# One engine fewer in the last barrier of the feed-forward tail

### What does this kernel compute?

```python
x = L0_attn_x                       # (8, 2048, 1024), one batch element per core
xn = _layernorm(x, axis=-1)
x = x + attn(xn, Wq, Wk, Wv, Wa, ba, Wo, gamma, beta) + ffn(xn, ...)
# ffn, D_IN 1024, D_HID 4096, _tlin(x, w, s) = einsum('bsi,oi->bso', x, w) * s:
h = silu(_tlin(x, w1_w, w1_s)) * _tlin(x, w2_w, w2_s)
h = gelu(_tlin(h, h1_w, h1_s))
h = gelu(_tlin(h, h2_w, h2_s))
return _tlin(h, w3_w, w3_s)
```

### Which lines change?

In `_ffn_tail`, the barrier behind the w3 stage is taken over TensorE, VectorE and ScalarE, no longer over GpSimd too. It is passed once in each half.

```diff
         b.h2_done = [b.tok("pe"), b.tok("ac"), b.tok("ve")]
         h_stage(w3_d, NHC, h_sb, None, NDC, s3c, "w3")
-        b.barrier()
+        b.barrier(engs=("tensor", "vector", "scalar"))
     return store_toks
```

### Where does the old version spend its time?

The page is one execution under the profiler, slowest core; times in us unless marked ns, Lnnn a source line. Parts: engine busy times, 40 slices in busy tenths (PEclk is TensorE's granted clock), DMA queues, the critical chain, the costliest instruction groups (busy, mean ns, idle before and its releaser), DMA issues.

```text
span 3093.2 us, 32687 instructions; the slowest of 8 cores (3081.7 to 3093.2 us)
## 1 busy us (share of the span) xinstructions
PE 2712.9 (88%) x13024; PEld 1247.6 (40%) x13024; DVE 396.8 (13%) x809; ACT 448.9 (15%) x776; POOL 170.2 (6%) x339
## 2 busy tenths in 40 slices
PE   1599756899999999999927996559999999999998
PEld 1244223344444444444413443224444444444443
DVE  3322245000000000000143223440000000000000
ACT  2211332000010000010022113311000100000100
POOL 0011000000000000000001110000000000000000
PEclk9999866999999999999968997669999999999999
DMA  5244210444443544444433541124444444444443
GB/s 110 45 78 76 48 28 15 83 80 76 75 82 55 96 72 79 79 72 84 97 119 62 79 78 28 28 40 84 71 79 79 72 82 70 81 75 75 82 82 82
DMA packets 72085, 222.39 MB, mean 72 GB/s; under 512 B 25856, under 2 KB 25856, under 8 KB 53504
## 3 DMA queue, kind: packets, MB, share of 16 engines
q0 software_dynamic: 44928, 195.06, 36.4%
q1 hardware_dynamic: 27008, 25.25, 2.8%
HBM read 406.93 MB, written 8.39 MB: 134 GB/s over the span
## 4 chain that ended last, share of the span: by engine, by line
PE 85%; DVE 6%; DMA 3%; issue 2%; ACT 2%; SPq 0%; DVEq 0%; ACTq 0%; POOL 0%; POOLq 0%
PE ph_h L829 64%; PE pu_h L443 14%; PE pa_h L536 3%; PE pa_h L790 1%; DMA acc_h<-xf 1%; DVE xn_h L394 1%; DMA hw_h<-h1t 1%; DVE acc_h L401 1%; DVE pm_q_h L684 1%; DVE pm_q_h L682 1%; DVE cinvp_s_h L642 1%; DMA w_s_h<-wa 1%; DVE Sbf L759 0%; DMA xin_h<-x 0%; DVE Sbf L755 0%
## 5 line engine op out<-in xcount | busy, mean ns | idle before, releaser
L829 PE MATMUL ph_h<-hbuf_h,hw_h 128*128 128x512 bf16 x5120 | 1109.6, 380 | 25.8 <-DMA hw_h<-h1t 23.7
L829 PE MATMUL ph_h<-g_h,hw_h 128*128 128x512 bf16 x4096 | 884.4, 379 | 2.2 <-ACT g_h L837 2.2
L829 PEld LDWEIGHTS ph_h<-hbuf_h,hw_h 128*128 128x128 bf16 x5120 | 501.6, 98 | 633.8 <-issue 32.9
L829 PEld LDWEIGHTS ph_h<-g_h,hw_h 128*128 128x128 bf16 x4096 | 400.6, 98 | 485.9 <-issue 3.1
L443 PE MATMUL pu_h<-xn_h,wub_h 128*128 128x512 bf16 x2048 | 446.5, 381 | 36.4 <-DMA wub_h<-w2t 36.4
L443 PEld LDWEIGHTS pu_h<-xn_h,wub_h 128*128 128x128 bf16 x2048 | 201.2, 98 | 281.2 <-issue 42.4
L843 DVE SCALAR_TENSOR_TENSOR acc_h<-ph_h,s3c,acc_h 128x512 f32<-128x512 f32 x32 | 24.0, 751 | 1997.8 <-PE ph_h L829 1997.8
L837 ACT ACTIVATE hbuf_h<-ph_h,hs2c 128x512 bf16<-128x512 f32 x128 | 88.0, 688 | 798.5 <-PE ph_h L829 798.5
L837 ACT ACTIVATE g_h<-ph_h,hs1c 128x512 bf16<-128x512 f32 x128 | 88.0, 687 | 781.2 <-PE ph_h L829 781.2
L459 DVE SCALAR_TENSOR_TENSOR hbuf_h<-pu_h,s2c,silu_h 128x512 bf16<-128x512 f32 x128 | 96.1, 751 | 372.0 <-ACT silu_h L454 365.3
L363 PE MATMUL pT_xn_h<-ident_b,xn_tile_h 128*128 128x128 bf16 x128 | 16.2, 307 | 145.1 <-DVE ln_tile_h L347 108.9
(11 more groups left out here) (90 smaller groups left out, 769.7 us busy)
## 6 DMA issues: line engine op xcount, KB each, us to landing
hw_h<-h1t POOLq DMA_DIRECT2D x64, 1024.0 KB, 8.2
hw_h<-h2t POOLq DMA_DIRECT2D x64, 1024.0 KB, 8.2
wub_h<-w1t POOLq DMA_DIRECT2D x64, 256.0 KB, 3.9
wub_h<-w2t POOLq DMA_DIRECT2D x64, 256.0 KB, 4.7
hw_h<-w3t POOLq DMA_DIRECT2D x16, 1024.0 KB, 9.1
xin_h<-x SPq DMA_DIRECT2D x16, 512.0 KB, 5.3
acc_h<-xf SPq DMA_DIRECT2D x16, 512.0 KB, 7.8
out<-acc_h SPq DMA_DIRECT2D x16, 512.0 KB, 8.8
```

The source lines that it names most:

```text
L829: e.matmul(bank[:, :], lhs, rhs, start=st, stop=sp))
```

### What were the times without the change?

| what | value |
|---|---|
| two timed runs | 3094.03 and 3388.41 us (median 3241.22) |
| profiled execution | 3094.81 us |
| its span, slowest core (6) | 3093.2 us |
| spans of the 8 cores | 3081.7 to 3093.2 us |
| TensorE busy | 2712.9 us (88%) |
| GpSimd busy | 170.2 us (6%) |
| chain that ended last: TensorE | 85% of the span |

### Faster or slower?

The edit hardly moved the run time (-0.16%).

The changed kernel takes 3090.76 us at the median, the kernel before on the same chip 3095.91 us. The ratio of the runs is 0.9984, with a 95% interval of 0.9978 to 0.999.

A forecast was written before the change was run, and what follows sets the result against it. The prediction took the kernel to be bound by TensorE, with 85% of the chain of waits. Its sum was 3094.0 minus 0.0, so 3094 us, 80% within 3080 to 3122 us.

The forecast's parts named there:

- The forecast of no change within 2%: Whole kernel: time stays within 2% of the kernel before, chance 0.96; faster or slower by over 2%, 0.02 each.
- the term of 0.0 us: Whole kernel: removing at most three GpSimd waits in each half, behind w3, was claimed to save 0.0 us.
- At the boundary between the halves nothing moves: Between the halves: GpSimd's first w1 and w2 loads still go out at 1643.67 us, after the layer norm's last addition.
- The other engines lose no wait: All engines but GpSimd: nothing removed, since their wait for GpSimd's count, which moves only in setup, was already left out.
- GpSimd may finish some 40 us earlier, which moves nothing: Program end: GpSimd's last instruction is at 3043.20 us, the chain ends on VectorE at 3084.22 us; gain claimed: nothing.
- the sum of 3094.0 minus 0.0: Whole kernel: 3094.0 us less a gain of 0.0 us, giving a forecast of 3094 us.
- The way to a slower time: Second half's start: GpSimd's shorter program shifts instruction fetches, delaying exposed first loads by 9 us, for 3103 us.

### Why was the prediction right, and where its sum was wrong?

**The forecast of no change within 2% held.** It was 3094 us in a range of 3080 to 3122 us; measured were 3090.76 us, and a ratio to the kernel before of 0.9984 (0.9978 to 0.999). A range 42 us wide can't tell a change of 0 us from one of 5 us, so its being met doesn't speak for the term of 0.0 us, which was wrong.

**At the boundary between the halves nothing moves: right.** The reason given was that GpSimd has nothing to do between the barrier behind w3 and the one behind the layer norm, and that the second asks for later counts of the same engines. In the trace of the changed kernel, GpSimd is idle for 128.39 us before its first w1 load, released by the same addition of the layer norm as before (125.99 us before). With the three-engine barrier in the first half alone the kernel took 3095.8 us, ratio 0.9998 (0.9988 to 1.0009).

**The other engines lose no wait: right.** The prediction said that only waits in GpSimd's program go, at most three in each half. The working instructions of all five engines stand in the same order as before, apart from the missing records of matmuls; GpSimd has six semaphore waits fewer, 568 instead of 574, and each of the other engines has as many as before.

**"GpSimd may finish some 40 us earlier, which moves nothing": wrong.** This is the step that failed, and the sum of 3094.0 minus 0.0 with it: the prediction let the last store alone end the program and put GpSimd's earlier finish at nothing. The term is 5.2 us. At the close of the program each engine's queue has one DRAIN instruction and then meets the others. The main cause of the measured gain is that GpSimd's drain, 7.906 us long in the kernel before, no longer starts behind the last barrier. Before, it started when VectorE's last sum was done (3085.1 us) and ended at 3093.0 us, 5.2 us after SyncE had seen the last store land and had drained (3087.8 us); the program closes when the later of the two is done. After, it starts at 3043.8 us, behind GpSimd's last load, and ends at 3056.7 us, so that the store alone sets the end. From the end of VectorE's last sum to the end of the span it was 8.2 to 8.3 us on the eight cores before, and is 3.0 to 3.1 us after.

**What shows it.** The three-engine barrier in the second half alone gave 3090.8 us and the same 3.0 to 3.1 us. With GpSimd made to wait for VectorE's last sum but one, the drain still took 7.906 us, but began 6.0 us before the last sum started and was done about 1.7 us before SyncE had seen the store land, and the time stayed low, at 3091.4 us, ratio 0.9984 (0.9974 to 0.9994). With GpSimd made to wait for the landing of the last store, the drain took 7.906 us once more, and the end came 11.0 us behind the last sum on every core, with a median time of 3098.3 us against 3095.9 us of the kernel before. That ratio alone, 1.0005 (0.9996 to 1.0015), is not clear of the noise; the stretch behind the last sum is. So the end is the later of two: the store seen to land, about 2.8 us after the end of the last sum, and the start of GpSimd's drain plus 7.9 us.

**How it could have been seen.** The prediction put a store behind the last sum and gave it no time. The page's median landing of a store, 8.8 us, seems to fill the 8.2 us from the last sum to the end of the span, but it is no price for this store. In the second half of the kernel before, the first five stores, each issued within 1 us of a weight load of 1024 KB, took 8.8 to 9.2 us, and the three behind the last weight load took 2.6 us each. The trace of the kernel before also had the 5.4 us wait of SyncE's queue at line 157, in the view of waits with SyncE chosen. The chain that ended last stops at VectorE's last sum (3084.22 us, 0.75 us) and leaves 8.2 us of a span of 3093.2 us without a name. A remainder like that is to be looked into.

**The way to a slower time**, later landing of the first weights of the second half, did not come about: the landing took 5.69 us instead of 4.54 us on the slowest core, where the prediction priced this way at 9 us, and over the eight cores 4.6 to 5.7 us instead of 4.5 to 5.4 us; and from GpSimd's first w1 load to its first attention load the median of the eight cores was 232.4 us after and 231.9 us before, a difference smaller than their spread.

### What carries over to other kernels?

Removing an engine from a barrier changed nothing here where the next wait of that engine is a later one, but behind the last barrier there is no next wait, and what an engine does to close the program comes into the open. Here GpSimd needed 7.9 us to drain and the last store was seen to land 2.8 us after the end of the last sum, so GpSimd should be let go at least 5 us before the end of the last computation: leave it out of the last barrier, and give it no work and no wait at the end. Right behind an issue of a load its drain took up to 15.3 us, so by the same sum its last issue should lie some 13 us before that end (an estimate; here it lay 41 us before). Read the close of the program in the queues' own instructions, since a chain and a timeline of working instructions don't show it.

### What did the runs show of the hardware that was not expected?

The drain of GpSimd at the close of the program took 7906 ns on every core wherever it started a good while after its last DMA issue: in the kernel before, with the change in the first half alone, and with GpSimd waiting for the last sum but one or for the last store. The other four engines drained in 7 to 17 ns. Where it came right behind the issue of GpSimd's last load of 1024 KB, it took 12.9 to 15.3 us in the changed kernel and 13.1 to 14.8 us with the change in the second half alone; on core 4 it outlasted the landing of that load (8.9 us) by 4 us.

It is no fixed price of a drain on GpSimd. At the start of the program, at 0.6 us, beside four small fills of constants and before its first DMA issue, GpSimd has another, of 184 ns, and of 186 ns on one core of one run. In the kernel before:

```profile
L131 POOLq DRAIN  x1: 186/186/186, 0.6 to 0.6; - x1
```

Whether the 7.9 us come from what GpSimd did in between, its DMA issues for instance, or from the close itself was not tried, and what GpSimd does in them stays open.

The last three stores of 512 KB, with no weight load beside them, landed in 2.6 us each, where the median of the sixteen stores was 8.8 us.
